# A convolution's band load cut into sixteen tap rows and one, and its map buffers split into two rings

**Trace summary.** The page is one execution under the profiler, slowest core; times in us unless marked ns, Lnnn a source line. Parts: engine busy times, 40 slices in busy tenths (PEclk is TensorE's granted clock), DMA queues, the critical chain, the costliest instruction groups (busy, mean ns, idle before and its releaser), DMA issues. The chain is left out here.

```text
span 2220.6 us, 31535 instructions
## 1 busy us (share of the span) xinstructions
PE 1889.1 (85%) x9952; PEld 994.1 (45%) x9952; DVE 1527.1 (69%) x2650; ACT 790.2 (36%) x1382; POOL 952.9 (43%) x1019
## 2 busy tenths in 40 slices
PE   7948898979899999999999974409999999999945
PEld 3424454445555455554555544304444444444424
DVE  5646566657788969898788985716666666666634
ACT  4622111112233222323223223305666666665610
POOL 8020000000434422535224447755777777777740
PEclk9978999989999999999999985559999999999976
DMA  9777788788888788877888839236666666666439
GB/s 301 188 182 181 192 190 200 183 203 205 208 216 223 201 219 210 216 211 209 217 216 220 218 99 208 66 93 170 168 163 168 171 173 166 162 166 170 117 126 353
DMA packets 274778, 418.90 MB, mean 189 GB/s; under 512 B 116224, under 2 KB 199204, under 8 KB 251645
## 3 DMA queue, kind: packets, MB, share of 16 engines
q1 hardware_dynamic: 171901, 355.55, 60.7%
q0 software_dynamic: 30112, 32.17, 5.5%
q10 hardware_dynamic: 72608, 29.25, 5.5%
HBM read 337.34 MB, written 89.60 MB: 192 GB/s over the span
## 5 line engine op out<-in xcount | busy, mean ns | idle before, releaser
L958 POOL DMA_INDIRECT token_rows<-gate_rows,gate_index x392 | 414.9, 1058 | 907.9 <-DVE gate_index L1286 794.2
L1164 DVE TENSOR_TENSOR prod<-z_ps,r_all 119x896 f32<-119x896 f32 x512 | 542.9, 1084 | 112.3 <-PE z_ps L1077 93.0
L1480 POOL DMA_INDIRECT mixed<-exp_mix,exp_xt x474 | 480.0, 1013 | 176.0 <-issue 126.5
L1081 PE MATMUL z_ps<-xq,band 112*119 112x448 f32 x1024 | 432.8, 558 | 52.6 <-DVE prod L1164 52.5
L1498 ACT ACTIVATE exp_hid<-exp_h_ps,exp_pack 128x384 f32<-128x384 f32 x632 | 330.1, 574 | 244.2 <-PE exp_h_ps L1534 244.2
L1081 PEld LDWEIGHTS z_ps<-xq,band 112*119 112x119 f32 x1024 | 180.2, 185 | 257.1 <-issue 173.7
L1534 PE MATMUL exp_h_ps<-exp_tok,exp_pack 64*128 64x384 f32 x1264 | 248.2, 511 | 13.3 <-issue 13.1
L990 ACT ACTIVATE ob<-o_ps 128x448 f32<-128x448 f32 x64 | 34.9, 545 | 590.5 <-PE o_ps L1094 586.3
L1542 PE MATMUL exp_y_ps<-exp_hid,exp_pack 128*64 128x384 f32 x1264 | 238.8, 499 | 0.0
L1094 PE MATMUL o_ps<-prod,pick 119*32 119x448 f32 x2048 | 236.3, 554 | 1.1 <-DVE prod L1164 0.3
L1075 PE MATMUL z_ps<-xq_hi,band_hi 119*119 119x448 f32 x512 | 206.3, 403 | 23.5 <-DVE xq_lo L1153 20.6
(11 more groups left out here) (195 smaller groups left out, 1937.0 us busy)
## 6 DMA issues: line engine op xcount, KB each, us to landing
xq<-xs SPq DMA_DIRECT2D x192, 896.0 KB
exp_pack<-packs SPq DMA_DIRECT2D x158, 258.5 KB
exp_xt<-token_rows SPq DMA_DIRECT2D x158, 120.0 KB
xs<-xpad SPq DMA_DIRECT2D x32, 448.0 KB, 5.0
co<-ob ACTq DMA_DIRECT2D x64, 224.0 KB, 15.4
xin<-in_x_dram SPq DMA_DIRECT2D x8, 1568.0 KB, 11.1
merge_yt<-mixed ACTq DMA_DIRECT2D x28, 448.0 KB, 6.0
mixed<-exp_mix,exp_xt POOLq DMA_INDIRECT x474
```

The lines of the kernel that those rows point to most:

```text
L958: pool.indirect_dma_start(out=token_rows[:, :], out_offset=bass.IndirectOffsetOnAxis(ap=index[b % RR][:, j:j + 1], axis=0), in_=rows[b % R ...
L1081: mm = nc.tensor.matmul(zt, band[t % BR][rows_in, at:at + MF], maps, start=True, stop=True)
L1164: nc.vector.tensor_tensor(prod[(NU * t + u) % PR][:, :, :].rearrange("p m (d x) -> p m d x", d=D), z_ps[(NU * t + u) % 3][0:MF, :, 0:CN].r ...
L1480: pool.indirect_dma_start(out=mixed[:, :], out_offset=bass.IndirectOffsetOnAxis(ap=xt[t % XT][:, j, ROW_ID:ROW_ID + 1].bitcast(U32), axis= ...
```

**Timings so far.**

| | us |
|---|---|
| median of 3 runs | 2219.6 |
| the profiled execution | 2222.73 |
| its span | 2220.6 |
| TensorE busy | 1889.1 (85%) |
| VectorE busy | 1527.1 (69%) |
| ScalarE busy | 790.2 (36%) |
| GpSimd busy | 952.9 (43%) |
| mean granted TensorE clock | 0.924 |

**Task.**

```python
r = einsum('bchw,oc->bohw', x, w1) + b1     # 64 -> 16 channels
r = relu(batchnorm(r))
ker = einsum('bchw,oc->bohw', r, w2) + b2   # 16 -> 49 taps x 16 groups, a filter per pixel
for i in range(7):
    for j in range(7):
        out += pad(x)[:, :, i:i + h, j:j + w] * ker[:, group, i * 7 + j]   # 4 channels a group
x = x + out
```

**Patch.** The band is loaded by two DMAs, one of 16 rows (112 partitions) and one of the last row (7 partitions), both counted on the buffer's semaphore. Bands have four buffers. The raw maps are in two rings: two buffers `xd` for strip 0, each free once `xq_lo` has been made from it, and six buffers `xq` for strips 1 and 2, where each strip of step t takes the buffer of the same strip of step t-3. Waits and counts follow.

```diff
--- before.py
+++ after.py
@@ -700,7 +700,7 @@
 
 
     XN = D * P8 * WP
-    XR, PR, BR, XC, SQ, RR = 8, 6, 3, 3, 2, 3
+    XD, XS, PR, BR, XC, SQ, RR = 2, 6, 6, 4, 3, 2, 3
     GS = len(STRIP_SETS[0])
     tab = tables
 
@@ -712,7 +712,8 @@
             return ctx.enter_context(nc.semaphore(name))
 
         r_all = sb("r_all", [MF, BLOCKS, PARITY, P8 * W])
-        xq = [sb(f"xq{i}", [KP, XN]) for i in range(XR)]
+        xd = [sb(f"xd{i}", [KP, XN]) for i in range(XD)]
+        xq = [sb(f"xq{i}", [KP, XN]) for i in range(XS)]
         xq_hi = [sb(f"xq_hi{i}", [KP, XN], F32R) for i in range(2)]
         xq_lo = [sb(f"xq_lo{i}", [KP, XN], F32R) for i in range(2)]
         band = [sb(f"band{i}", [KP, BN]) for i in range(BR)]
@@ -778,7 +779,8 @@
 
         r_in = [sem(f"r_in{i}") for i in range(5)]
         r_ready = sem("r_ready")
-        x_in = [sem(f"xq_in{i}") for i in range(XR)]
+        xd_in = [sem(f"xd_in{i}") for i in range(XD)]
+        xq_in = [sem(f"xq_in{i}") for i in range(XS)]
         band_in = [sem(f"band_in{i}") for i in range(BR)]
         x_hi = sem("x_hi")
         x_lo = sem("x_lo")
@@ -823,9 +825,10 @@
         def strip_of(t, i):
             return STRIP_SETS[quarter_of(t)[0]][i]
 
-        def raw_uses(slot, upto_strip):
-
-            return sum(32 if m % GS == 0 else 16 for m in range(upto_strip + 1) if m % XR == slot)
+        SINGLES = GS - 1
+
+        def single_of(t, i):
+            return SINGLES * t + i - 1
 
         def window(t, m, r):
             return (IN0[r] - MROWS * m - BAND_LEAST[quarter_of(t)[0]]) * F
@@ -853,26 +856,29 @@
                 if t >= BR:
                     sp.wait_ge(b_lo, t - BR + 1)
                     sp.wait_ge(z_done, NU * (t - BR) + NU)
-                src = bass.AP(vf, g * V_G + (TAP0 + PAD - (MROWS - 1) + BAND_LEAST[s]) * F,
-                              [[F, max(KR)], [V_J, K], [1, BN]])
-                sp.dma_start(band[t % BR][:, :], src).then_inc(band_in[t % BR], 16)
+                at = g * V_G + (TAP0 + PAD - (MROWS - 1) + BAND_LEAST[s]) * F
+                for row, count in ((0, 16), (16, max(KR) - 16)):
+                    src = bass.AP(vf, at + row * F, [[F, count], [V_J, K], [1, BN]])
+                    sp.dma_start(band[t % BR][row * K:(row + count) * K, :], src).then_inc(band_in[t % BR], 16)
 
             def load_maps(t, i):
-                n = GS * t + i
-                slot, r = n % XR, strip_of(t, i)
-                if n >= XR:
-                    was, kind = divmod(n - XR, GS)
-                    if kind == 0:
-                        sp.wait_ge(x_lo, was + 1)
-                    else:
-                        sp.wait_ge(z_done, NU * was + LAST_UNIT[kind] + 1)
+                r = strip_of(t, i)
+                if i == 0:
+                    into, landed = xd[t % XD], xd_in[t % XD]
+                    if t >= XD:
+                        sp.wait_ge(x_lo, t - XD + 1)
+                else:
+                    n = single_of(t, i)
+                    into, landed = xq[n % XS], xq_in[n % XS]
+                    if n >= XS:
+                        sp.wait_ge(z_done, NU * (t - XS // SINGLES) + LAST_UNIT[i] + 1)
                 par, g, top = quarter_of(t)[1], t % G, IN0[r]
                 base = (par * H + top) * XS_H + g * XN
-                sp.dma_start(xq[slot][0:16 * K, :],
-                             bass.AP(xs, base, [[XS_H, 16], [1, K], [1, XN]])).then_inc(x_in[slot], 16)
+                sp.dma_start(into[0:16 * K, :],
+                             bass.AP(xs, base, [[XS_H, 16], [1, K], [1, XN]])).then_inc(landed, 16)
                 if i == 0:
-                    sp.dma_start(xq[slot][16 * K:17 * K, :],
-                                 bass.AP(xs, base + 16 * XS_H, [[1, K], [1, XN]])).then_inc(x_in[slot], 16)
+                    sp.dma_start(into[16 * K:17 * K, :],
+                                 bass.AP(xs, base + 16 * XS_H, [[1, K], [1, XN]])).then_inc(landed, 16)
 
             def load_r(part):
                 first_block, end, i = R_PARTS[part]
@@ -965,17 +971,16 @@
         @block.scalar
         def _(act):
             def split_band(t):
-                act.wait_ge(band_in[t % BR], (t // BR + 1) * 16)
+                act.wait_ge(band_in[t % BR], (t // BR + 1) * 2 * 16)
                 if t >= 2:
                     act.wait_ge(z_done, NU * (t - 2) + LAST_UNIT[0] + 1)
                 nc.scalar.activation(band_hi[t % 2][:, :], band[t % BR][:, :], ACT.Copy).then_inc(b_hi, 1)
 
             def split_maps(t):
-                slot = GS * t % XR
-                act.wait_ge(x_in[slot], raw_uses(slot, GS * t))
+                act.wait_ge(xd_in[t % XD], (t // XD + 1) * 2 * 16)
                 if t >= 2:
                     act.wait_ge(z_done, NU * (t - 2) + LAST_UNIT[0] + 1)
-                nc.scalar.activation(xq_hi[t % 2][:, :], xq[slot][:, :], ACT.Copy).then_inc(x_hi, 1)
+                nc.scalar.activation(xq_hi[t % 2][:, :], xd[t % XD][:, :], ACT.Copy).then_inc(x_hi, 1)
 
             def relu(part):
                 first_block, end, i = R_PARTS[part]
@@ -1056,12 +1061,12 @@
         def _(pe):
             def filters(t, u):
                 i, parts = UNITS_OF[quarter_of(t)[0]][u]
-                r, n = strip_of(t, i), GS * t + i
+                r, n = strip_of(t, i), single_of(t, i)
                 if u == 0:
                     pe.wait_ge(b_lo, t + 1)
                     pe.wait_ge(x_lo, t + 1)
                 elif u == LAST_UNIT[0] + 1 or u == LAST_UNIT[1] + 1:
-                    pe.wait_ge(x_in[n % XR], raw_uses(n % XR, n))
+                    pe.wait_ge(xq_in[n % XS], (n // XS + 1) * 16)
                 if NU * t + u >= 3:
                     pe.wait_ge(weighted, NU * t + u - 2)
                 rows_in = slice(0, KR[r] * K)
@@ -1076,7 +1081,7 @@
                         nc.tensor.matmul(zt, hi, maps[1], start=False, stop=False)
                         mm = nc.tensor.matmul(zt, lo, maps[0], start=False, stop=True)
                     else:
-                        maps = xq[n % XR][rows_in, :].rearrange("p (d i w) -> p d i w", d=D, i=P8)[
+                        maps = xq[n % XS][rows_in, :].rearrange("p (d i w) -> p d i w", d=D, i=P8)[
                             :, :, 2 * q:2 * q + 2, 0:W]
                         mm = nc.tensor.matmul(zt, band[t % BR][rows_in, at:at + MF], maps, start=True, stop=True)
                 mm.then_inc(z_done, 1)
@@ -1143,14 +1148,13 @@
         @block.vector
         def _(dve):
             def low_parts(t):
-                slot = GS * t % XR
                 dve.wait_ge(b_hi, t + 1)
                 if t >= 2:
                     dve.wait_ge(z_done, NU * (t - 2) + LAST_UNIT[0] + 1)
                 nc.vector.tensor_tensor(band_lo[t % 2][:, :], band[t % BR][:, :],
                                         band_hi[t % 2][:, :].bitcast(F32), ALU.subtract).then_inc(b_lo, 1)
                 dve.wait_ge(x_hi, t + 1)
-                nc.vector.tensor_tensor(xq_lo[t % 2][:, :], xq[slot][:, :],
+                nc.vector.tensor_tensor(xq_lo[t % 2][:, :], xd[t % XD][:, :],
                                         xq_hi[t % 2][:, :].bitcast(F32), ALU.subtract).then_inc(x_lo, 1)
 
             def weigh(t, u):
```

**Effect.** The edit saved 2.7% of the run time.

The changed kernel takes 2160.4 us in the median of four runs (2157.8 to 2162.8), against 2220.0 of four runs of the kernel before: ratio 0.9726, with a 95% interval of 0.970 to 0.9753, or 60 us. The forecast was 2169, range 2154 to 2196, faster.

A forecast was written before the change was run, and what follows sets the result against it. The prediction took the single DMA engine carrying the whole band to bound the convolution stage. Savings of 24 + 11 + 14 + 2 = 51 us from 2222.7 gave 2171.7, or 2169 us on the median's base, range 2154 to 2196.

The forecast's parts named there:

- The bottleneck: Convolution stage: all 119 band rows go through one DMA engine, up to 7.9 us a step, and SP's next issue sticks.
- Steps 1 to 17: Convolution steps without gate work: fall from 16.87 us each to TensorE's 15.44, saving 24 us.
- floor of 15.44 us: Length of the one convolution step taken to wait for nothing, with TensorE busy for 15.16 us of it.
- Start: Start of the convolution: map 0 comes 7 us earlier and step 0 loses 4 us, saving 11; bounds 4 and 13.
- First gate steps: Steps 18 to 25, first with gate chunks: shorter waits for chunks save 14 us; bounds 8 and 16.
- Steps 26 to 62: Later convolution steps: transfers are already ahead and chunk waits mostly given back, so 2 us saved; bounds 0 and 6.
- Rings and waits alone: New map rings, fourth band and new waits without the split: loads start up to some 8 us sooner, 0 to -5 us.
- Rival (b): Band load: splitting does nothing because the stuck issue is only map backlog; 2215 to 2228 us, say 2221; chance 0.07.
- Rival (c): Convolution: stores of ob starve behind more queued maps and slow the steps; 2265 us; chance 0.04.
- Rival (a): Convolution: all sixteen DMA engines bound, split strip still 0.7 us late a step; 2194 us; chance 0.13.

The follow-up runs named there:

- The split alone: The kernel before with only its band load cut into DMAs of 16 rows and one row, old buffers and waits kept: 2156.6 us, ratio 0.9694; repeated 2163.0 us, 0.9704.
- the rings alone: The changed kernel with its band loaded in one DMA of 17 rows again, new map rings, four bands and waits kept: 2234.5 us, ratio 1.0032 to the kernel before.
- the cut by columns: The kernel before with its band loaded in two DMAs, each keeping all 119 partitions and taking half of the columns: 2307.0 us, ratio 1.0354.
- half: The kernel before with half of the band's columns in one 17-row DMA, the other half in DMAs of 16 rows and one row: 2175.7 us, ratio 0.9773.
- twice: The kernel before with its 17-row band DMA issued a second time, into buffers that nothing reads: 2550.0 us, ratio 1.145.

**Why the prediction was right, and where it was off.**

- **The bottleneck** (one engine carries all of the band, SP sticks behind it): right. The split alone, the rings alone, the cut by columns, half and twice show it. Its size was put too high: I took up to 7.9 us a step for the band, the time of a landing, and a second band on the engine added 4.7 to 5.5 us a step.
- **Steps 1 to 17, 24 us**: measured 26.7, close to the forecast partly by luck, as a sum of two errors. The floor of 15.44 us was too high: I took one step as free of waits that still held 0.28 us of wait and whose neighbours I didn't read: it is step 8, and step 9 behind it takes 23.21. The steps run at 14.88. That is 9.5 us more over 17 steps. The late stores of steps 3 to 5 took 7.1 back (260.09 - 253.00). The loss of 1.43 us a step was a mean; 18.1 us of it lay in steps 4 and 9.
- **Start, 11 us**: measured 8.9, of which the first matmul gave 8.0 (162.19, not 170.21; 7 forecast) and step 0 only 0.9 (20.95, not 21.82; 4 forecast). Map 0 was in time (xq_hi at 157.82; 158.5 forecast). But I had VectorE need the second part of r_all only for strip 1; its wait, before the first product, is for both parts:

```profile
152.15 0.40 ACT L977 ACTIVATE band_hi<-band 119x238 fp32r<-119x238 f32 x1 [8.30 <-DMA band<-vf]
...
157.82 1.91 ACT L983 ACTIVATE xq_hi<-xd 119x2048 fp32r<-119x2048 f32 x1 [5.26 <-DMA xd<-xs]
...
162.96 1.14 ACT L989 ACTIVATE r_all<-r_all,affine 119x896 f32<-119x896 f32 x1 [3.23 <-DMA r_all<-ones_rows]
...
169.00 1.13 ACT L989 ACTIVATE r_all<-r_all,affine 119x896 f32<-119x896 f32 x1 [4.91 <-DMA r_all<-ones_rows]
...
170.16 2.09 DVE L1168 TENSOR_TENSOR prod<-z_ps,r_all 119x896 f32<-119x896 f32 x2 [8.12 <-ACT r_all L989]
```

  It starts at 170.16, 8.12 us after it could have.
- **First gate steps, 14 us**: measured 19.9. My norm for them, 17.85 us a step, was that of the later steps; they run at 17.32, since steps 18 to 20, before the first scores, take only 16.4 to 16.9. The 9.45 us wait for chunk 0 is gone.
- **Steps 26 to 62, 2 us**: measured 7.2, outside the bounds of 0 to 6. TensorE's waits for chunks (7.9 us there before) are gone, and by the difference of the stretches they had cost about that; I had them given back.
- **Rings and waits alone, 0 to 5 us faster**: with the unsplit band they were 7 us slower (1.0032), and beside the split nothing can be told.
- **Rival (b)** fell with the split alone, and with it what the Trainium skill's rule in "DMA: Bandwidth & Descriptors" (rules for kernel authors) would have given: the two transfers to disjoint partitions did pay, because the one did not use all engines. The trace agrees with the other rule of the Trainium skill on that page (section on why a DMA increments its semaphore by 16), that the count of engines is the largest up to 16 that divides both outermost dims: 17 by 119 gave a share of 0.06, one of sixteen.
- **Rival (c)**, late stores, is not the outcome but is in it. I put the point from which it decides at 31 us of landing; the executions part between 29.6 and 34.8. I gave it 15.4 us by the median of the whole stage, where the first steps, with all engines full (share 1.02 from 190 to 270 us), reach 34.8. Its argument against, that eight map buffers give the backlog the same ceiling, failed there: the longest landing was 15.3 us before and 34.8 after. From 270 to 430 us it held, 17.0 and 16.9.
- **Rival (a)** fell: the share in steps 1 to 17 is 0.94, more than the 0.85 I gave, and the strips are in time all the same.

**What to carry to other kernels.**

When a DMA's issue takes far longer than its neighbours', look at what was issued before it, and at the share of the DMA engines meanwhile: here one sixteenth was a transfer that went to one engine, and a cut of its outer dimension mended it where a cut of its columns did not. Read the steps one by one before you take a mean: two of seventeen held half of the loss. A queue that one engine blocked was not helped by buffers or an earlier issue. Once loads are no longer held up they press on the stores that share the engines, and the ring of the stores, sized for the old pace, is the next thing to look at; there, less traffic in the full stretch brought the landings down, and a third buffer only moved the wait.

**What the runs showed that I had not expected.**

The band's time on its one engine went mostly by bytes: 238 rows of 476 bytes landed 8.3 us after the queue let them go, 119 of 952 bytes 7.9. A store issued by ScalarE can block ScalarE: with three ob buffers one took 6.60 us to issue instead of 0.37, though its buffer was free. And the same kernel, run again in another series, came out on either side of a threshold: steps 1 to 17 of the split alone took 253.00 us where its latest store landed in 29.0 us, and 261.52 where it took 36.8.
